# Filter stage: who normalises the first two strips, in what pieces, and when GpSimd starts

## What was changed

Strip 0 is normalised by VectorE in four quarters of 32 rows (before: one of 32 rows and one of 96). Strip 1 is normalised by ScalarE, by an Identity activation with scale and bias, also in four quarters, one ahead of each of ScalarE's first four copies (before: by VectorE, in one piece). GpSimd starts with strip 2 after strip 0 is complete (before: at once). PE waits for strips 0 and 1 by quarter. VectorE's adding to strip 0 waits for the quarters of strip 1; that to later strips waits for the next strip only.

```diff
@@ -244,8 +244,9 @@
         s_scb = sem("first_s_spread")
         s_vb = sem("first_v_ready")
         s_mb = sem("first_v_measured")
-        s_strip = sem("strip_ready")
-        s_next = rsem("next_strip_ready", "pool")
+        s_first = sem("quarter_of_first_strip_ready")
+        s_second = sem("quarter_of_second_strip_ready")
+        s_next = sem("next_strip_ready")
         s_ones = sem("window_ones_set")
         s_pt = sem("patches_transposed")
         s_pc = rsem("patches_copied", "act", DEEP)
@@ -323,11 +324,12 @@
                                         start=True, stop=True)
             return last
 
-        def norm_strip(eng, done, s, t, u, lo, hi):
-
-            eng.tensor_scalar(strip[:, u, :, lo:hi].rearrange("p h w -> p w h"),
-                              X3[:, ds(s * W + t * OW + (lo - 1), hi - lo), :], rstd, nmr,
-                              ALU.mult, ALU.add).then_inc(done, 1)
+        def strip_quarter(t, q, lo, hi):
+
+            return strip[:, t % DEEP, q * QH:(q + 1) * QH, lo:hi].rearrange("p h w -> p w h")
+
+        def x_quarter(s, t, q, lo, hi):
+            return X3[:, ds(s * W + t * OW + lo - 1, hi - lo), q * QH:(q + 1) * QH]
 
         def y_piece(i, j, m):
 
@@ -505,14 +507,10 @@
                 def to_patches(t, u, q):
 
                     nn = (s * STRIPS + t) * QUARTERS + q
-                    if q == 0:
-                        pe.wait_ge(s_next, s * (STRIPS - 2) + t + 1)
-                        if u == 1:
-
-                            pe.wait_ge(s_strip, s * 3 + 3)
-                    if u == 0 and q == 1:
-
-                        pe.wait_ge(s_strip, s * 3 + 2)
+                    if t < 2:
+                        pe.wait_ge((s_first, s_second)[t], s * QUARTERS + q + 1)
+                    elif q == 0:
+                        pe.wait_ge(s_next, s * (STRIPS - 2) + t - 1)
                     pe.wait_ge(s_pc, slot(nn))
                     for k in range(QP):
                         rows = strip[:, u, q * QH + k * PH:q * QH + (k + 1) * PH, :]
@@ -541,7 +539,6 @@
                             filtered(t + u, q)
 
 
-                pe.wait_ge(s_strip, s * 3 + 1)
                 to_patches(0, 0, 0)
                 for i in range(0, STRIPS // DEEP):
                     strips(i * DEEP, DEEP)
@@ -769,14 +766,15 @@
                 stage_end(act, s, 1)
 
 
-                for i in range(0, STRIPS // 2):
-                    for w in range(2 * QUARTERS):
-                        q = w % QUARTERS
-                        nn = (s * STRIPS + i * 2) * QUARTERS + w
-                        act.wait_ge(s_pt, nn + 1)
-                        act.wait_ge(s_cv, slot(nn * 2 + 1))
-                        act.activation(patch[:, q, :, :].rearrange("p a b -> p (a b)"), ps[:, q, :], ACT.Copy
-                                       ).then_inc(s_pc, 1)
+                for n in range(STRIPS * QUARTERS):
+                    if n < QUARTERS:
+                        act.activation(strip_quarter(1, n, 0, PW), x_quarter(s, 1, n, 0, PW), ACT.Identity,
+                                       scale=rstd, bias=nmr).then_inc(s_second, 1)
+                    nn = s * STRIPS * QUARTERS + n
+                    act.wait_ge(s_pt, nn + 1)
+                    act.wait_ge(s_cv, slot(nn * 2 + 1))
+                    act.activation(patch[:, n % QUARTERS, :, :].rearrange("p a b -> p (a b)"), ps[:, n % QUARTERS, :], ACT.Copy
+                                   ).then_inc(s_pc, 1)
                 stage_end(act, s, 2)
 
 
@@ -1043,6 +1041,10 @@
                     nn = (s * STRIPS + t) * PAIRS + j
                     q, par = j // 2, j % 2
 
+                    if t == 0:
+                        dve.wait_ge(s_second, s * QUARTERS + min(q + 1, QUARTERS - 1) + 1)
+                    elif j == 0 and t < STRIPS - 1:
+                        dve.wait_ge(s_next, s * (STRIPS - 2) + t)
                     dve.wait_ge(s_cv, after(nn, 2 * DEEP))
                     dve.wait_ge(s_x2, after(nn - 1, 2 * RING))
                     src = ps[:, DEEP + 2 * (q % 2) + par, 0:2 * OW * OH].rearrange("p (k w h) -> p w k h", k=2, h=OH)
@@ -1070,7 +1072,6 @@
 
                 def add_strip(t, ow):
 
-                    dve.wait_ge(s_next, s * (STRIPS - 2) + t + (2 if ow == OW else 1))
                     for j in range(PAIRS):
                         add_pair(t, j, ow)
                         if j in SPANS:
@@ -1079,11 +1080,10 @@
 
 
                 dve.memset(strip[:, 0, :, 0:1], 0.0)
-                for rows in (slice(0, QH), slice(QH, H)):
-                    dve.tensor_scalar(strip[:, 0, rows, 1:PW].rearrange("p h w -> p w h"),
-                                      X3[:, ds(s * W, PW - 1), rows], rstd, nmr, ALU.mult, ALU.add).then_inc(s_strip, 1)
-                norm_strip(dve, s_strip, s, 1, 1, 0, PW)
-                dve.wait_ge(s_strip, s * 3 + 3)
+                for q in range(QUARTERS):
+                    dve.tensor_scalar(strip_quarter(0, q, 1, PW), x_quarter(s, 0, q, 1, PW), rstd, nmr,
+                                      ALU.mult, ALU.add).then_inc(s_first, 1)
+                dve.wait_ge(s_first, (s + 1) * QUARTERS)
                 alone(dve)
                 for i in range(0, STRIPS // 3):
                     for u in range(3):
@@ -1301,13 +1301,16 @@
                 pool.memset(xw[:, :, :, :, 2 * C:HALF], 1.0).then_inc(s_ones, 1)
                 pool.drain()
 
+                pool.wait_ge(s_first, (s + 1) * QUARTERS)
                 for t in range(2, STRIPS):
                     if t >= DEEP:
                         pool.wait_ge(s_pt, (s * STRIPS + t - DEEP + 1) * QUARTERS)
                     if t == STRIPS - 1:
 
                         pool.memset(strip[:, t % DEEP, :, LAST_W + 1:PW], 0.0)
-                    norm_strip(pool, s_next, s, t, t % DEEP, 0, PW if t < STRIPS - 1 else LAST_W + 1)
+                    hi = PW if t < STRIPS - 1 else LAST_W + 1
+                    pool.tensor_scalar(strip[:, t % DEEP, :, 0:hi].rearrange("p h w -> p w h"),
+                                       X3[:, ds(s * W + t * OW - 1, hi), :], rstd, nmr, ALU.mult, ALU.add).then_inc(s_next, 1)
                 coefficients(2)
                 stage_end(pool, s, 2)
                 for n in range(NB):
```

## What the kernel has to compute

```python
def _gn(v, G=32, eps=1e-05):          # 32 groups for 32 channels: mean and variance of each image and channel
    ...
    return ((g - m) / jnp.sqrt(s + eps)).reshape(v.shape)

def _L1_conv_ref(x, kernel):          # 4x4 filter (1,3,3,1) x (1,3,3,1), the same for every channel
    xp = jnp.pad(x, ((0, 0), (1, 2), (1, 2), (0, 0)))
    w = jnp.tile(kernel[:, :, None, None], (1, 1, 1, C))
    return lax.conv_general_dilated(xp, w, window_strides=(1, 1), padding='VALID',
                                    dimension_numbers=('NHWC', 'HWIO', 'NHWC'), feature_group_count=C)

x = x + _L0_conv_ref(_gn(x), ...)
x = x + _L1_conv_ref(_gn(x), L1_conv_kernel)      # the filter stage
x = x + _L2_conv_ref(_gn(x), ...)
x = x + _L3_conv_ref(_gn(x), ...)
```

## The kernel as it stood

| | before |
|---|---|
| median of three runs | 870.48 us |
| the profiled execution: its time, its span | 870.68 us, 868.3 us |
| busy in the span: PE, VectorE, ScalarE, GpSimd | 77%, 64%, 63%, 28% |
| filter stage, first pass: from the first normalising to VectorE's last statistics | 172.3 to 239.5 us |
| filter stage, first pass: first transposes of a quarter | start 172.97 us, 1.11 us |
| PE's granted clock, first pass, by slices of 1 us | 0.50 from 171 to 181 us, 1.00 from 182 us on |
| filter stage, second pass: first normalising | 509.85 us |
| steady part: transposes of one quarter (L519 x4), matmuls of one quarter (L530 x8) | 0.60 us, 1.14 us |
| steady part: from one quarter's transposes to the next one's | 1.41 to 1.43 us |

### Profiler output for the unedited kernel

How to read it: one execution, slowest core, us unless ns; L and a number is a source line. 1 busy time by engine, 2 the same in 40 slices (tenths; PEclk the granted TensorE clock), 3 DMA queues, 4 the chain that set the end, 5 groups by cost and what they waited for, 6 DMA issues and landing times. The chain is left out here.

```text
span 868.3 us, 22823 instructions
## 1 busy us (share of the span) xinstructions
PE 666.4 (77%) x9588; PEld 431.0 (50%) x9588; DVE 559.8 (64%) x1163; ACT 544.3 (63%) x564; POOL 244.9 (28%) x285
## 2 busy tenths in 40 slices
PE   4467677479968889789988849968889978736773
PEld 4322222179956656555411129966655578214552
DVE  4657767599944445346589989974435535958761
ACT  3899999434345557699889723426556700736874
POOL 4521111177045510000000047305540000028872
PEclk9889999989989999799999979979999979558987
DMA  9532221000000000000000000000000000003867
GB/s 296 166 87 86 82 66 50 1 1 2 1 2 4 5 3 2 0 2 2 24 4 2 1 1 1 2 1 3 4 3 3 2 25 1 0 1 97 242 197 239
DMA packets 59908, 37.15 MB, mean 43 GB/s; under 512 B 1952, under 2 KB 59424, under 8 KB 59808
## 3 DMA queue, kind: packets, MB, share of 16 engines
q1 hardware_dynamic: 59808, 35.71, 13.6%
HBM read 18.93 MB, written 16.78 MB: 41 GB/s over the span
## 5 line engine op out<-in xcount | busy, mean ns | idle before, releaser
L744 ACT ACTIVATE work<-X,l0s 128x2048 f32<-128x2048 f32 (+2 forms) x80 | 138.7, 1765 | 5.0 <-POOLq L310 5.0
L759 ACT ACTIVATE work<-ps 128x2048 f32<-128x2048 f32 x64 | 121.2, 1894 | 21.7 <-PE ps L442 21.3
L778 ACT ACTIVATE work<-ps 128x512 f32<-128x512 f32 x80 | 47.8, 597 | 90.9 <-PE ps L519 90.9
L442 PE MATMUL ps<-work,cst 32*32 32x512 f32 x2048 | 74.7, 609 | 37.6 <-ACT work L759 26.6
L530 PE MATMUL ps<-cst,work 128*128 128x143 f32 x640 | 93.5, 290 | 1.9 <-DVE X L1060 1.9
L530 PEld LDWEIGHTS ps<-cst,work 128*128 128x128 f32 x640 | 84.7, 194 | 2.4 <-ACT work L778 2.3
L1250 POOL TENSOR_TENSOR co<-mv,cst 128x1 f32<-128x1 f32 x7 | 1.3, 191 | 294.0 <-DVE mv L879 201.3
L978 DVE TENSOR_TENSOR X<-X,ps 128x512 f32<-128x512 f32 x64 | 43.7, 683 | 59.9 <-PE ps L455 59.9
L455 PE MATMUL ps<-work,w2d 128*32 128x512 f32 x512 | 69.5, 611 | 2.2 <-ACT work L759 2.2
L796 ACT ACTIVATE work<-ps 128x520 f32<-128x520 f32 x64 | 38.7, 605 | 50.4 <-PE ps L579 50.4
L412 PEld LDWEIGHTS ps<-cst,X 128*128 128x128 f32 x512 | 63.8, 207 | 10.1 <-issue 10.1
(11 more groups left out here) (140 smaller groups left out, 1252.2 us busy)
## 6 DMA issues: line engine op xcount, KB each, us to landing
out<-work SPq DMA_DIRECT2D x64, 256.0 KB, 3.2
work<-x SPq DMA_DIRECT2D x16, 512.0 KB, 5.5
work<-x SPq DMA_DIRECT2D x32, 256.0 KB, 2.8
work<-choose SPq DMA_DIRECT2D x8, 128.0 KB, 2.6
cst<-consts SPq DMA_DIRECT2D x1, 1009.5 KB, 9.9
cst<-consts SPq DMA_DIRECT2D x1, 64.0 KB, 2.0
```

The costliest lines, as they stand in the source:

```text
L442: last = pe.matmul(ps[C * m:C * m + C, g, :], wg[rows, m, C * g:C * g + C], y_piece(i, j, m)[rows, :], start=True, stop=True)
L744: act.activation(o, x_in.rearrange("p (j n) -> p j n", n=BANK), ACT.Gelu, scale=l0s[:, at:at + 1], bias=l0s[:, at + MULTI:at + MULTI + 1]) ...
L759: act.activation(zb[:, k % ZDEEP, :, :], ps[:, 0:4, :], ACT.Gelu).then_inc(s_zs, 1)
```

## Forecast, written ahead of the run

The prediction took PE to be bound by VectorE's normalising at the filter stage's start, then by PE's clock; 4.8 us for PE and up to 6 for VectorE gave 5.2 a pass, twice: 10.4 off 870.5, forecast 860.3 us, range 856.5 to 865.5.

## Timing with the edit

New time over old: 0.9872, so faster.

The changed kernel takes 859.67 us (median of five runs, 853.34 to 864.48) against 870.48 us. The ratio is 0.9872, with a 95% interval of 0.9831 to 0.9913. The profiled execution took 860.17 us, with a span of 858.2 us.

A forecast was written before the change was run, and what follows sets the result against it.

The forecast's parts named there:

- 5.2 us a pass: Filter stage, run twice: gain taken per pass, between 4.8 us for PE and up to 6 for VectorE; 10.4 us in all.
- VectorE's normalising keeps PE from its steady pace at the start: Start of filter stage: PE waits for VectorE's normalising until 183.89; after the change third-quarter matmuls start near 179.1, 4.8 us earlier.
- PE's clock then limits strip 0: Strip 0 after the change: PE's clock, at 0.5, should be back near 177.7; a slow quarter takes about 2.8 us, a fast one 1.4.
- VectorE, nearly full in the steady part, gains more than PE: Steady part of the filter stage: VectorE may gain up to 6 us, against 4.8 us for PE's third-quarter matmuls.
- GpSimd's later start: Strip 2 on GpSimd: starts about 2.2 us later, needs 4.3 us or less a strip, not wanted before about 186; costs nothing.
- 3.2 us of strip 0's second piece as contention: Strip 0's 1440-element piece on VectorE: 4940 ns beside GpSimd, about 1.75 us at the first piece's rate; some 3.2 us is contention.
- the removal of strip 1 from VectorE: Strip 1's normalising: its 5.45 us leave VectorE and go to ScalarE as four activations fitting between the copies.
- The price of a ScalarE quarter: Strip 1 on ScalarE: each of four activations priced at 0.60 us, like its 512-element copy.
- The case in which the change was to make the kernel slower: Strided ScalarE quarter of 2.5 us or more: PE gets a quarter every 3.1 us or later, time 873 us; slower 0.04.

## Afterwards

### Why the prediction was right, and where it was not

The prediction gave 860.3 us, from 5.2 us a pass; the kernel took 859.67 us, from 5.65 and 5.45 us. (Twice 5.2 us off 870.5 is 860.1.) That the two times lie within 0.7 us is partly luck, as single executions of the changed kernel ran from 853.34 to 864.48 us. The passes are the better test, and of what was to bring the gain one step failed.

**The main cause.** VectorE and GpSimd cannot normalise at the same time: a `tensor_scalar` on VectorE is not over until the whole GpSimd instruction in front of it is. Before, strip 0's second piece (1440 elements, 4.92 us) and strip 1 (2048 elements, 5.45 us) each sat behind a GpSimd instruction of 3.9 to 4.9 us; alone they take 1.57 and 2.01 us. PE got its second quarter late, and VectorE was ready for its first addition only 10.7 us after the stage began. With only the wait for GpSimd added to the kernel before, and everything else left as it was, the passes fell from 67.2 to 61.2 and 61.3 us and the kernel to 860.03 us, the whole gain. With the wait left out of the changed kernel, the time was 869.64 us, 0.999 of before (0.9947 to 1.0034).

**What held.**
- That VectorE's normalising keeps PE from its steady pace at the start: the third quarter's matmuls moved from 183.89 to 179.03 us, where 179.1 had been forecast.
- That PE's clock then limits strip 0: it was to be back near 177.7 us, and the slice from 177 to 178 shows 0.76. With the clock kept at 1.00 by transposes ahead of the stage, whose results nobody uses, the pass became 1.2 us shorter. The time given for the clock came without a working that leads to it: the 3.5 us of unbroken work that had been read before would end at 176.5 us when counted from PE's start at 173.0, and PE worked on from there with hardly a gap. So its fit is in part luck.
- That VectorE, nearly full in the steady part, gains more than PE: it came to strip 1 at 183.03 instead of 188.93 us, 5.9 us earlier, and the stage ended 5.65 us earlier.
- That GpSimd's later start, 2.3 us after VectorE's, costs nothing: in the changed kernel no engine waited for GpSimd's strips. What the prediction entered as a start that costs nothing was itself the source of the gain.

**Where it failed.**
- The prediction read 3.2 us of strip 0's second piece as contention with GpSimd, and then let the removal of strip 1 from VectorE stand as a gain by itself, with all its 5.45 us. Most of the 5.45 us of strip 1 was contention too: alone, the same instruction takes 2.01 us. Moving it to ScalarE brought nothing. With strip 1 on VectorE and GpSimd waiting for both strips, the passes are 61.16 and 61.31 us, 0.4 to 0.5 us shorter than with the move. Why was not tested; in the first pass VectorE is 0.1 us behind at strip 1 in the changed kernel, and nearly 0.4 at the end.
- The kind of contention. The prediction didn't say whether the two engines run side by side at a lower rate or take turns, and the number of pieces decides between them: with GpSimd's wait left out, four quarters took 9.09 us where two pieces had taken 5.36. With GpSimd's instructions cut into four as well, the same quarters took 4.74 us.
- The price of a ScalarE quarter: 0.60 us was taken from a copy out of PSUM into contiguous memory; the quarter, which writes every sixteenth element, takes 1.28 us. It didn't matter at PE's low clock. It did with PE's clock kept at 1.00, where ScalarE paced the strip at 1.60 us a quarter. The case in which the change was to make the kernel slower, a quarter of 2.5 us or more, stayed far. Its 873 us come from no sum: with a quarter every 3.1 us from 172.2 us on, the matmuls of the fourth would start near 184.6 us, an estimate that takes PE's clock as back by then, and before they started at 185.38.
- The size: 5.2 us a pass was 0.25 to 0.45 us short. In the first pass the third quarter's matmuls came 4.86 us earlier, VectorE came to strip 1 5.9 us earlier, and the pass ended 5.65 us earlier. So VectorE's gain counted for more than it had been given.

The page of the Trainium skill "SBUF — State Buffer", section "SBUF: two separate sides", says that GpSimd shares a pair of ports with VectorE's instructions in a mode that uses two ports, and that it is an exclusive lock held for a whole instruction and not a split of bandwidth. The traces agree: with the wait left out, GpSimd's instruction of 3.89 us held up a VectorE piece of 0.59 us of own work until 4.08 us were over, and with GpSimd's instructions in pieces, one of 1.30 us held it up until 1.49 us were over. That the `tensor_scalar` here runs in such a mode is not shown by them.

### What to carry to other kernels

Where two instructions of VectorE and GpSimd overlap and both are much longer than alone, find out first whether they take turns: if so, the wait goes by the length of the other's instruction, and cutting one's own into pieces makes it worse (9.09 us for four pieces against 5.36 for two). The cheapest cure here is to hold back the one that isn't needed yet, with a single wait (passes of 61.2 and 61.3 us); the next is to cut up the instructions of the engine that isn't urgent (61.9 us). An engine is not overloaded because its instructions look long; an instruction that waits for its turn counts as busy in the profile (VectorE 1.00 in every slice from 173 to 183 us before). So ask what the same instruction takes alone before moving it.

### What the runs showed of the hardware

- VectorE's `tensor_scalar` from SBUF to SBUF in float32 with a result at a step of 16 elements takes turns with GpSimd's: 480 elements take 0.59 us alone and 4.08 us beside a GpSimd instruction of 3.89 us. Alone, 2048 elements take 2.01 us, about one element a nanosecond.
- VectorE's additions to `X` with one input in PSUM do not take turns: 286 elements take 0.43 to 0.45 us while GpSimd works without a break (at 180 to 187 us in the changed kernel) and 0.43 us while it is idle (at 229 to 233 us before). The statistics of 208 elements take 0.37 us in both.
- ScalarE needs 1.28 us for 512 elements from SBUF to SBUF with a result at a step of 16 elements, and 0.60 us for its 512-element copy out of PSUM. The page "ScalarE: Activation LUTs" of the Trainium skill, section "What ACT_TABLE_LOAD costs", gives 186 ns and 0.833 ns an element, and about 93 ns more for each scale or bias that is a column of 128 values; both are such columns here, which makes 0.80 us for 512 elements, an estimate by that page. The measurement is 0.48 us above it, and it decides. What of this is the step was not tried.
- TensorE's clock fell from 2.4 to 1.2 GHz (granted clock 1.00 to 0.50) in the gap ahead of the stage, in which PE had no work, and 44 transposes in that gap whose results nobody uses kept it at 1.00.
